# Emptying score units at places of their own: one table of work dealt out anew in a fused vision-and-text attention and FFN kernel

## The diff under test

In `ORDER`, the numbers 0, 1 and 2 now place only TensorE's filling of a score unit. The new names `empty0`, `empty1` and `empty2` place the emptying of that unit by ScalarE or VectorE. TensorE skips these names. All units, bank fills, starred work and banks are dealt out over the steps anew. No instruction is added, dropped or given to another engine, except that fills use the other of the two banks in some cases. On GpSimd the image differences and the edge sum stand together behind the first low part and the second statistics, and the second low part stands behind `h_bias`. SyncE's code is the same. The lines that place work only in the first two bodies (weights) are in the table too.

```diff
 ORDER = {
-    0: [0, "pv3", "xt0", 1, 2, "y2", "mt1"],
-    1: [0, 1, "otok3", "xt1", 2],
-    2: [0, "low_bv", 1, "ont1", "qk0", 2],
-    3: [0, 1, "*scales1", "proj0", "*split", 2],
-    4: [0, "qk1", "*tern0", "*high0", "*tern2", 1, "mt2", "proj1", 2, "*wo"],
-    5: [0, 1, "*norm2", "*tern1", "pv0", "qk2", 2],
-    6: [0, 1, "qk3", "*normalize2", "low01", 2, "*high1", "low23", "otok0", "v01"],
-    7: [0, 1, "x2t0", "*split", 2, "low45", "x2t1"],
-    8: [0, "*edges", 1, 2, "pv1", "ffn0", "mt3"],
-    9: [0, "w1t0", 1, 2, "ffn1"],
-    10: [0, 1, "ffn2", "*square0", "*tern3", "otok1", 2],
-    11: [0, "ffn3", "*scales2", "*square2", 1, "v2", "ffn4", "*round2", "*proj0", "scale2", "low67", "*split", 2],
-    12: [0, 1, "ffn5", "w1t1", "*square4", "ffn6", "*proj1", 2, "w1t2", "ffn7", "*square6"],
-    13: [0, 1, 2, "mt0", "*round6", "pv2", "*norm1", "w2t0"],
-    14: [0, "w1t3", 1, "w2t1", 2, "ont0", "y0", "w2t2"],
-    15: [0, 1, "*split", "w2t3", 2, "y1", "*normalize1", "otok2"],
+    0: [0, 1, "empty0", "empty1", 2, "empty2", "xt0", "pv3"],
+    1: [0, 1, "empty1", "empty0", "xt1", "mt1", 2, "*scales1", "empty2", "low_bv"],
+    2: [0, 1, "otok3", "empty0", "empty1", "y2", "ont1", 2, "empty2"],
+    3: [0, 1, "qk0", "empty1", "proj0", "empty0", "*tern0", "*scales2", "qk1", "*tern1", "*split", 2, "*tern2",
+        "*high0", "empty2"],
+    4: [0, "qk2", 1, "low01", "*tern3", "empty1", 2, "empty0", "empty2", "proj1", "qk3", "mt2", "*norm2", "scale2"],
+    5: [0, 1, "empty0", "low23", "empty1", 2, "empty2", "pv0"],
+    6: [0, 1, "empty1", 2, "empty0", "empty2", "v01", "low45", "otok0", "*wo"],
+    7: [0, "*normalize2", 1, "empty1", "empty0", 2, "low67", "empty2", "*split", "x2t0", "x2t1"],
+    8: [0, 1, 2, "*edges", "*proj0", "empty0", "empty2", "*proj1", "empty1", "pv1"],
+    9: [0, 1, "empty1", "*high1", 2, "empty0", "mt3", "ffn0", "ffn1", "empty2", "w2t0", "ffn2", "w1t0"],
+    10: [0, "w1t1", 1, "empty0", 2, "empty1", "v2", "empty2", "w2t1", "ffn3", "otok1"],
+    11: [0, "*square0", 1, "empty0", 2, "empty1", "empty2", "w2t2", "*square2", "*split", "ffn4", "ffn5"],
+    12: [0, "*round2", 1, "empty1", 2, "w2t3", "*square4", "empty0", "ffn6", "empty2", "ffn7", "*square6"],
+    13: [0, 1, 2, "empty0", "w1t2", "empty2", "empty1", "*round6", "pv2", "mt0"],
+    14: [0, 1, "*norm1", "empty0", "empty1", 2, "empty2", "ont0", "y0"],
+    15: [0, 1, 2, "empty1", "w1t3", "otok2", "*normalize1", "empty0", "y1", "empty2", "*split"],
 }
+EMPTY = {"empty0": 0, "empty1": 1, "empty2": 2}
 BANK_OF = {name: k for k, names in enumerate((
-    "xt0 otok3 mt1 ont1 proj0 qk2 mt2 otok0 x2t0 ffn1 pv1 mt3 otok1 v2 ffn5 ffn7 pv2 otok2 y0 low_bv low45 w1t0 w1t1 w1t3 w2t1 w2t2".split(),
-    "pv3 y2 xt1 qk0 qk1 proj1 pv0 qk3 v01 x2t1 ffn0 ffn2 ffn3 ffn4 ffn6 ont0 mt0 y1 low01 low23 low67 w1t2 scale2 w2t0 w2t3".split(),
+    "xt0 otok3 mt1 ont1 proj0 qk2 pv0 otok0 qk3 x2t0 ffn1 pv1 mt3 otok1 v2 ffn5 ffn6 ont0 pv2 otok2 low01 low23 low45 low67 w1t0 scale2 w2t0 w2t2 w2t3".split(),
+    "pv3 y2 xt1 qk0 qk1 proj1 mt2 v01 x2t1 ffn0 ffn2 ffn3 ffn4 ffn7 mt0 y0 y1 low_bv w1t1 w1t2 w1t3 w2t1".split(),
 )) for name in names}
 # GpSimd
-                if has("load", it):
-                    differences(it + 2)
                 if has("next", it):
                     low_part(nxt, 0)
                 if has("prev", it):
                     make_rstd(1, it - 1)
+                if has("load", it):
+                    differences(it + 2)
+                    sum_edges(it + 2)
                 if has("next", it):
-                    low_part(nxt, 1)
...
                     pool.tensor_tensor(h_bias[:, :, :], h_new[:, :, :],
                                        bias_bc[:, 1:2, :].to_broadcast([P, NT, D]),
                                        ALU.add).then_inc(h_bias_ready, 1)
+                    low_part(nxt, 1)
                 if has("load", it):
-                    sum_edges(it + 2)
                     image_tokens(it + 2)
 # ScalarE ("exp") and VectorE ("max")
-                        if name in (0, 1, 2):
-                            what, t, k = UNITS[second][name]
+                        if name in EMPTY:
+                            what, t, k = UNITS[second][EMPTY[name]]
```

## The program it belongs to

```python
h = tokens_of_images(x)                       # two 2x2 filters, |.| summed, clipped: (32, 256, 256)
h = concatenate([h, txt], axis=1)             # 32 images of S = 256 + 77 = 333 rows of 256
h = h + attn(layernorm(h))                    # 16 heads of 16, distance bias, softmax over 333 keys
h = h + ffn(layernorm(h))                     # ternary weights 256 -> 1024 -> 256 plus a low-rank term
# attn: probs = softmax(q @ k.T / 4 - slope(head) * |i - j|);  out = (probs @ v) @ W_out.T + b_out
# ffn:  r = max(0, h1);  h2 = bitlinear(r * r)
```

## The kernel as it stood

| | |
|---|---|
| median of 3 runs | 1701.06 us (1699.01 to 1703.38) |
| the profiled execution | 1702.71 us, span 1700.9 us |
| busy: TensorE / VectorE / ScalarE / GpSimd | 90% / 79% / 65% / 39% of the span |
| mean granted TensorE clock | 0.979 |

### Its profile

One profiled execution on the slowest core, in us unless ns is written; L12 is line 12 of the kernel. 1 busy time (PEld: TensorE's weight loads), 2 busy tenths in 40 slices (PEclk: granted clock), 3 DMA queues, 4 the chain that ended last, 5 costly groups with the idle time before them and its releaser, 6 DMA issues.

```text
span 1700.9 us, 53262 instructions
## 1 busy us (share of the span) xinstructions
PE 1536.6 (90%) x15622; PEld 973.9 (57%) x15622; DVE 1350.4 (79%) x4841; ACT 1106.1 (65%) x2666; POOL 655.4 (39%) x521
## 2 busy tenths in 40 slices
PE   4779999999999999999999999999999999999985
PEld 2345556666555666655666655565655556566554
DVE  5878888888888888888888888888888888888742
ACT  2456766667676666767666676766667676666652
POOL 4114434344443434444333434433343443333212
PEclk9779999999999999999999999999999999999997
DMA  4111222221122212112221211222121122221100
GB/s 127 55 44 54 72 71 70 65 66 48 58 71 70 70 60 70 46 60 71 70 70 60 70 46 60 71 69 70 61 69 47 59 71 69 70 61 57 46 26 16
DMA packets 120028, 105.79 MB, mean 62 GB/s; under 512 B 30004, under 2 KB 111076, under 8 KB 119992
## 3 DMA queue, kind: packets, MB, share of 16 engines
q1 hardware_dynamic: 119992, 105.33, 20.1%
HBM read 23.14 MB, written 10.91 MB: 20 GB/s over the span
## 4 chain that ended last, share of the span: by engine, by line
PE 48%; DVE 16%; issue 14%; SPq 7%; ACT 6%; POOL 4%; DMA 3%; DVEq 1%; ACTq 0%; POOLq 0%
PE bank L1086 25%; PE bank L1059 9%; PE slot L1035 8%; SPq L435 5%; DVE slot L832 5%; POOL act_T_low L526 3%; DMA q_aug<-max_rows 3%; ACT relu_T L683 3%; DVE row_max L832 2%; PE bank L1078 2%; DVE act_T_high L969 2%; PE bank L1096 1%; PE slot L1040 1%; SPq L442 1%; DVE o_norm L881 1%
## 5 line engine op out<-in xcount | busy, mean ns | idle before, releaser
L832 DVE CUSTOM_DVE_ANT_0 slot<-slot,dist 128x333 f32<-128x333 f32 (+1 forms) x1536 | 738.3, 528 | 114.0 <-PE slot L1035 97.0
L645 ACT ACTIVATE probsT<-slot 128x333 f32<-128x333 f32 (+1 forms) x1536 | 574.9, 442 | 170.0 <-PE slot L1040 169.4
L526 POOL TENSOR_TENSOR act_T_low<-relu_T,act_T_high 128x666 fp32r<-128x666 f32 x128 | 205.3, 1604 | 211.6 <-ACT relu_T L683 174.6
L1035 PE MATMUL slot<-q_aug,k_aug 62*128 62x333 f16 (+1 forms) x1536 | 244.8, 315 | 32.0 <-DMA q_aug<-max_rows 25.2
L1035 PE MATMUL slot<-k_aug,q_aug 48*128 48x333 f16 (+1 forms) x1536 | 242.9, 312 | 6.5 <-DVE row_max L832 2.5
L1059 PE MATMUL bank<-probsT,v_sb 128*32 128x333 f32 (+1 forms) x3072 | 247.3, 454 | 1.4 <-DMA v_sb<-v_next 0.5
L1086 PE MATMUL bank<-w2T,act_T_high 128*128 128x256 f32 (+1 forms) x768 | 195.3, 293 | 21.8 <-POOL act_T_low L526 20.5
L832 DVE DVE_READ_ACCUMULATOR2_ANT row_max<- 128x1 f32 (+1 forms) x1536 | 214.0, 139 | 0.0
L1040 PEld LDWEIGHTS slot<-blocks 64*128 64x128 f16 (+1 forms) x3072 | 164.2, 102 | 40.0
L1086 PE MATMUL bank<-w2T,act_T_low 128*128 128x256 f32 (+1 forms) x768 | 186.4, 282 | 0.0
L1086 PE MATMUL bank<-x2T_high,w1T_high 128*128 128x333 f16 x512 | 159.3, 311 | 28.6 <-DVE relu_T L933 26.4
(11 more groups left out here) (133 smaller groups left out, 2878.0 us busy)
## 6 DMA issues: line engine op xcount, KB each, us to landing
v_sb<-v_next SPq DMA_DIRECT2D x32, 768.0 KB, 3.7
q_aug<-qk_parts SPq DMA_DIRECT2D x768, 20.8 KB, 1.9
k_aug<-qk_parts SPq DMA_DIRECT2D x768, 20.8 KB, 1.9
h_old<-h_bias SPq DMA_DIRECT2D x32, 384.0 KB, 2.6
imgA<-x_dram SPq DMA_DIRECT2D x32, 256.0 KB, 2.7
out_dram<-x SPq DMA_DIRECT2D x32, 256.0 KB
imgB<-x_dram SPq DMA_DIRECT2D x32, 128.0 KB, 2.5
q_aug<-max_rows SPq DMA_DIRECT2D x256, 2.6 KB
```

Source lines behind the costliest of these rows:

```text
L526: pool.tensor_tensor(act_T[1][:, m:m + 2, :], relu_T[:, m:m + 2, :], act_T[0][:, m:m + 2, :].bitcast(F32), ALU.subtract).then_inc(squares_ ...
L645: last = act.activation(probsT[0:rows(t), h % RING, t, :], slot[k][0:rows(t), i, 0:S], ACT.Exp, scale=slope(h) / UNIT)
L832: last = dve.tensor_tensor_reduce(slot[k][0:rows(t), i, 0:S], slot[k][0:rows(t), i, 0:S], dist[0:rows(t), (2 - t) * P:(2 - t) * P + S], 1. ...
L1035: last = pe.matmul(slot[k][0:rows(t), a, 0:S], lhs, rhs, start=True, stop=(what == "max"))
```

## Measured

The kernel now needs 4.2% less time.

The changed kernel takes 1628.92 us (1627.31 to 1630.75, 4 runs) against 1701.23: 0.9575 of the time before (95% interval 0.9557 to 0.9594), 72 us less. The forecast was 1627. The profiled execution took 1627.31 for a span of 1625.5.

The account below looks back on a forecast made before the run. TensorE was taken as the bound, so its waits and changes of work could be won. A 12.9 plus B 34.3 gave a 47.2 us period, 2.47 less, times 30 is 74 us: 1627 against the median, range 1600 to 1655.

Parts of the forecast that it names:

- Part A: From qk1's fill to step 8's exp unit: 13.11 us before, forecast 12.9, bounds 12.8 to 13.9.
- SyncE's chain: qk1, ScalarE's taking, VectorE's cast, SyncE's issues, step 8's exp unit: 1.06 + 0.63 + 0.10 + 11.12, ending last there.
- the deeper rival: SyncE's chain is shorter than read and TensorE alone bounds A: 12.1 + 33.7 = 45.8, 1585 us; chance 0.05.
- Part B: The rest of the period: 36.56 us before, 33.7 without its waits, plus 0.6 of new waits, forecast 34.3.
- The runs: TensorE's runs of fills between score units: each costs about 0.2 us; three fewer in B save 0.6.
- the listed waits of 1.79: TensorE's old waits in B, all taken out of the forecast: 0.85 + 0.55 + 0.21 + 0.18 us per period.
- The units moved to A: Step 3's exp unit and step 4's first max unit now follow qk1, taking 0.47 us out of B.
- At no cost: Moves priced at nothing because covered: y2, ScalarE's edges operation, GpSimd's order; weight work counted nothing, 5 us either way.
- y2's move: y2 goes from step 0 to step 2; VectorE's wait at proj0 for GpSimd's later sum is covered by 1.2 us.
- ffn7's wait of 0.85: TensorE waits before ffn7 for ffn5's bank, behind two units and a split stretched to 1.58; forecast 0.2 left, at ffn6.
- The waits did not come back: Rival: TensorE finds slots full as often as before, period 48.2 to 49.4, 1657 to 1693 us; chance 0.2.
- the slower rival: VectorE's in-order queue stands at units TensorE has not written, 0.72 us each; at 16 units 1789 us; chance 0.1.

Follow-up runs that it names:

- the experiment with GpSimd: Changed kernel with the two transfers of group 2's row maxima issued by GpSimd, not SyncE: 1626.7 us, ratio 0.9567.
- the strict rotation: Changed kernel with the loop's 37 fills alternating strictly between the two banks, nothing else moved: 1644.27 us, ratio 0.9674.
- the experiment that put five back: Changed kernel with the third unit of steps 0, 9, 10, 12 and 15 filled inside the run of fills, 22 runs instead of 17: 1647.59 us.
- step 7 undone: Changed kernel with the emptying put back right behind the filling in step 7 alone, ScalarE's normalizing behind an exp unit: 1690.47 us.
- the collision put back: Changed kernel with step 11's split moved behind step 12's rounding, where GpSimd's second subtraction runs: 1690.02 us, ratio 0.9924.

## Review

### Why the prediction was right, and where it was not

**Part A**, forecast 12.9, measured 12.96. The chain's pieces are 1.06, 0.63, 0.15 and 11.12; the gap ahead of the cast was taken at 0.10. SyncE's chain does end last, as the wait for the maxima shows. What was incomplete is that next to SyncE's chain only TensorE's own work of 12.1 was counted in A, with 0.8 to spare: the experiment with GpSimd shows a second chain, through VectorE's queue and pv1's bank, at the same end. A itself did shrink to 12.19 there, but the deeper rival's 45.8 did not come, as the wait moved to pv1.

**Part B**, forecast 34.3, measured 34.38. The sum is right, its terms are off in both directions, so that it fits this closely is partly luck. The waits of B now are 0.39 + 0.27 + 0.19 = 0.85, forecast 0.3 + 0.2 + 0.1 = 0.6, each a little short. The runs were priced 0.2 and cost 0.12 to 0.15 where they are put back, so three of them 0.4 instead of 0.6. What made up for them was not measured by itself. Gaps of the old kernel too short for its list of waits, for which I had widened the range, it was not: TensorE's idle time in B was 0.28 + 1.44 = 1.72, and the listed waits of 1.79 fill it. It is in TensorE's busy time, which fell from 34.84 to 33.36 in B. The units moved to A (0.47) and the three runs (0.4) are 0.9 of these 1.48; what the other 0.6 is stays open.

**At no cost.** y2's move is: VectorE takes proj0 at 835.77, GpSimd's sum of 1.83 had ended at 834.83. GpSimd's new order is not neutral: undoing it costs 35 us. It was put down as covered because I looked only at who waits for GpSimd, and not at what its instructions do to VectorE's while they run, although the stretched split stood in the rows. The time came out right because the change has the order that works; for the forecast that was luck.

**The share of the split.** The forecast counted it only as one cause of ffn7's wait of 0.85. Moved alone, it gives 1.35 a period: ffn7's wait, 0.32 of y0's and the 0.18 ahead of mt0. That is more than half of the change's 2.37, from 49.72 to 47.35.

**The own places.** The forecast gave them no price. In this table they are needed: without them it is slower than the old one. That is not a gain of 122 us by them, since the rest of the table was dealt out with them in view.

**The rivals.** The waits did not come back: the lists add up to 3.0 a period before and 2.0 now. Fills that follow each other into the same bank, five now for three, carry three of these waits (0.45, 0.27 and 0.19), and the strict rotation that takes them away costs more than they do. VectorE's waits for units that TensorE has not written were 2.9 in the image shown of the old kernel and are 1.5 in that of the new (4 of them still), so the slower rival was far off in the change. Its mechanism is real on another engine: ScalarE stood so in step 7 as soon as one emptying was put too early.

What stays open: what the remaining 1.0 us of the period's 2.37 is beside the fewer runs (0.6 to 0.75 by the experiment that put five back). Smaller waits it is not, as the list of the old kernel with the split moved adds up to 1.7 a period and that of the changed kernel to 2.0. TensorE's busy time is 45 us lower than in that run, 1.5 a period, and five runs are half of that. Two things were not tried: to shorten both chains of A at once, and to give the emptying its own places in the old table.

### What to carry to other kernels

An instruction whose duration varies ninefold at the same size has probably met another engine: find with which, and move it into that engine's gap before anything larger is redone; here one name in a list was worth 38 us. When queues are in order, a result that others wait for should stand ahead of an emptying that has to wait itself. And when a wait is named last in a stretch, take it away in an experiment before building on it: the next chain may end within a tenth of a microsecond of it.

### What the runs showed of the hardware that I had not expected

A wait of 2.23 us on TensorE cost another 1.56 behind it in the period shown, where pv1's fill ran at the 1.2 GHz level (granted clock 0.50), in the kernel with step 7 undone; 6 of 25 periods had the same wait and kept 1.00. The same goes for the collision put back: waits of 1.4 and 0.4 in step 13, a mean clock of 0.98, and half of its periods 1.0 longer. Around the 0.7 to 0.9 us waits of the old and the changed kernel the stretches read have 1.00 all along, so a wait can have a second price that no sum of idle time shows, and it does not fall due each time. A small VectorE instruction of 0.17 us on SBUF took 0.87 to 1.58 in the meetings with a GpSimd subtraction shown here, and ended with it.
